# Attention and quantised feed-forward on one core: the head outputs change layout through DRAM instead of through TensorE transposes

## The chip, the cores and the metric

The kernel runs on one core of one Trainium2 chip. The metric is the device time of one execution in microseconds (us). The engines are named as the profile names them: PE is TensorE (PEld its weight loads), DVE is VectorE, ACT is ScalarE, POOL is GpSimd, SP is SyncE, whose queue issues every DMA of this kernel.

## The reference

For each of 8 batches of 1024 rows of 256 numbers (all float32): an attention with 16 query heads, 4 key/value heads and a head size of 16, a residual, a layer norm; then a feed-forward on int8 (one scale for the whole activation, so it starts only when every batch is through the attention), bias, residual, layer norm. What matters here is the attention:

```python
xn = x * rsqrt(mean(x*x) + EPS) * norm_w
q, k, v = xn @ w_q, xn @ w_k, xn @ w_v          # q and k times a rope table
scores = einsum('brknd,bkmd->brknm', q5, k) / sqrt(16), causal
p = softmax(scores)
s = einsum('brknm,bkmd->brknd', p, v)            # back to (batch, 1024, 256)
x = layernorm(x + (x + s @ w_o))
```

## The kernel before, in words

A batch is worked off in 4 units of 4 heads, and a unit in 12 steps of a table (`STEPS_OF_UNIT`): the 1024 queries of the unit are two chunks of 512, the first chunk has 4 key tiles of 128, the second 8. So a batch has 48 steps. In one step PE computes the transposed scores of the four heads of the next step (`scores_t`, into a ring of three PSUM banks `ps_t`), ACT takes their exp into `prob`, POOL masks the diagonal tiles (`mask`), and PE multiplies by the values (`times_v`) into the single bank `ps_o`, all four heads side by side: 32 partitions a head, of which 16 are the head's output and one (number 16) is the softmax denominator. The row maxima that the exp needs are found beforehand by a second product of queries and keys: 39 "maximum banks" a unit (`bank`), which PE fills in a ring of three PSUM banks `ps_m` and DVE reduces. They run ahead: from step 8 of a unit the banks of the unit after the next are filled, so from step 32 those of the next batch. At step 8 of each unit PE transposes the finished maxima (job "max", L517); ACT copies them, and three small DMAs (L425) bring them into row 96 to 98 of the query stack `qst`, where `scores_t` of the next unit needs them, from PE's step 11 on.

Everything else is a "job" with a step of its own (table `JOBS`), done by PE at the end of that step in the one PSUM bank `ps_j`, and read by DVE at the start of the next step or by ACT two steps on. Those that matter here:

- "out" (8 a batch): ACT copies `ps_o` to `o_sb` (`read_output`, L763), PE transposes it in four 128x128 pieces (L523), DVE takes the reciprocals of the denominators (L899) and multiplies by them into `s_sb`, rows by model columns (L902).
- "sT" (4 a batch): PE transposes two tiles of `s_sb` again (four pieces, L530), ACT copies them to `sT` (L724).
- "wo" (4 a batch): PE multiplies `sT` by `w_o` (L536), DVE adds the residual and takes statistics (L908 to L919).

The jobs "xT", "kv", "q", "vT" prepare the next batch in steps 13 to 27. Its queries and keys are split into three bfloat16 parts (ACT and POOL, `PART_STEPS` 22 to 30), stored to DRAM (`store_parts`, L400) and loaded back as stacks of 96 rows (`load_k`, `load_q`, L407). `load_q(half)` loads two units with twelve DMAs.

The order of each engine is written out by hand: all five go through the same 48 steps, and the number of maximum banks in a step comes from `banks_at`, which shares a stretch's banks over its steps by a room that counts the step's score columns, `PE_ROOM` of its job and `DVE_ROOM` of the job before. SP's queue is one list a batch (function `batch` under `block.sync`), in which a DMA whose wait has not come holds back all behind it.

At the end of the last batch the last two "wo" jobs have to wait for the last "out" and "sT"; then come the last layer norm, the maximum over all rows, and the feed-forward.

## Time and profile before

| | us |
|---|---|
| median of 3 runs | 1248.49 (1245.96 to 1254.57) |
| profiled execution | 1249.05 |
| its span, first to last instruction | 1246.9 |

| engine | busy us | share of the span |
|---|---|---|
| PE | 1146.2 | 92% |
| PEld | 498.5 | 40% |
| DVE | 1012.1 | 81% |
| ACT | 914.6 | 73% |
| POOL | 421.1 | 34% |

A batch in the middle takes 132 to 133 us. In the timeline a row is: start, length, engine, line, operation, output and inputs, how many instructions were merged (x), and in brackets how long the engine sat idle before it and what ended that. The recorded length of a matmul has a modelled tail, so two neighbours overlap; the distance from one start to the next is what it takes on PE. In a row of windows stand the stretch, its length, the busy time of PE, PEld, DVE, ACT and POOL with their instructions, PE's granted clock (1.00 is 2.4 GHz, 0.50 is 1.2 GHz), the mean busy share of the 16 DMA engines and GB/s.

### The profile page before, as it was taken

To read this page: it belongs to the slowest core of one execution; us is meant where nothing else is said; L and a number is where in the kernel's file an instruction comes from. 1 tells how busy PE (TensorE), PEld (TensorE's weight loads), DVE (VectorE), ACT (ScalarE), POOL (GpSimd) and SP (SyncE) were. 2 spreads that over 40 slices of the span, in tenths; PEclk is the share of its full clock that TensorE was granted. 3 is DMA by queue.
4 is the path that set the end of the run, shared out by engine and by line. 5 is a ranking of instruction groups with operands and counts; after the bars stand their busy time and mean duration, and the time that the engine had idled before them with its cause. 6 is when DMAs were issued, how large, how long until landed. Compare 5 with 4: busy or idle time off the path is not lost.

```text
span 1246.9 us, 23552 instructions
## 1 busy us (share of the span) xinstructions
PE 1146.2 (92%) x7461; PEld 498.5 (40%) x7461; DVE 1012.1 (81%) x3194; ACT 914.6 (73%) x2134; POOL 421.1 (34%) x631
## 2 busy tenths in 40 slices
PE   5499989999999999999999999999999999988664
PEld 2123433444344434543354434543454335334442
DVE  5588778888888888888888887888888888953898
ACT  4147767788777877687778777787768776876797
POOL 2013432235223521443223522352244321223586
PEclk9569999999999999999999999999999999999665
DMA  3732460305130343006120603033300611000123
GB/s 109 160 52 69 149 128 9 45 2 104 39 53 2 65 78 53 2 14 129 27 28 2 115 28 51 2 68 75 53 2 16 127 30 25 2 2 1 34 102 135
DMA packets 45818, 68.23 MB, mean 55 GB/s; under 512 B 10240, under 2 KB 27392, under 8 KB 45696
## 3 DMA queue, kind: packets, MB, share of 16 engines
q1 hardware_dynamic: 45696, 66.74, 26.1%
q8 instruction: 60, 0.98, 0.4%
q14 instruction: 62, 0.51, 0.2%
HBM read 41.81 MB, written 24.12 MB: 53 GB/s over the span
## 4 chain that ended last, share of the span: by engine, by line
PE 73%; POOL 6%; issue 6%; DVE 5%; DMA 4%; ACT 3%; SPq 2%; POOLq 0%; ACTq 0%; DVEq 0%
PE ps_o L585 21%; PE ps_t L567 19%; PE ps_m L553 18%; PE ps_j L536 4%; PE ps_j L508 3%; POOL qkv L1206 3%; PE ps_j L523 2%; ACT prob L754 2%; PE ps_j L503 2%; DMA scratch<-parts 2%; DMA qst<-max_rows 1%; DVE masked L937 1%; PE ps_j L530 1%; PE ps_j L497 1%; POOL z_rstd L1156 1%
## 5 line engine op out<-in xcount | busy, mean ns | idle before, releaser
L754 ACT ACTIVATE prob<-ps_t 128x512 f32<-128x512 f32 (+3 forms) x1536 | 686.9, 496 | 246.1 <-PE ps_t L567 242.0
L937 DVE CUSTOM_DVE_ANT_0 masked<-ps_m,causal 128x128 bf16<-128x128 f32 (+3 forms) x1024 | 446.9, 486 | 77.2 <-PE ps_m L553 70.3
L567 PE MATMUL ps_t<-qst,kst 99*128 99x512 bf16 (+3 forms) x1536 | 480.0, 330 | 8.4 <-DMA qst<-max_rows 6.5
L553 PE MATMUL ps_m<-kst,qst 96*128 96x512 bf16 (+3 forms) x1536 | 453.4, 336 | 23.8 <-DMA qst<-scratch 18.4
L941 DVE TENSOR_REDUCE maxes<-ps_m 128x1 f32<-128x512 f32 x512 | 331.6, 685 | 54.5 <-PE ps_m L553 49.6
L1171 POOL TENSOR_SCALAR_AFFINE_SELECT prob<-prob 128x512 f32<-128x512 f32 x256 | 163.1, 637 | 583.6 <-ACT prob L754 583.6
L585 PE MATMUL ps_o<-prob,vst 128*32 128x512 f32 (+3 forms) x3072 | 328.6, 500 | 4.0 <-ACT o_sb L763 2.7
L553 PEld LDWEIGHTS ps_m<-kst,qst 96*128 96x128 bf16 x1536 | 140.4, 98 | 285.2 <-DVE maxes L937 92.8
L567 PEld LDWEIGHTS ps_t<-qst,kst 99*128 99x128 bf16 x1536 | 147.8, 98 | 185.4 <-ACT prob L754 109.2
L585 PEld LDWEIGHTS ps_o<-prob,vst 128*32 128x32 f32 x3072 | 61.5, 108 | 130.9 <-issue 84.8
L937 DVE DVE_READ_ACCUMULATOR2_ANT maxes<- 128x1 f32 x1024 | 84.9, 83 | 0.0
L1127 POOL TENSOR_TENSOR rest<-qkv,parts 128x512 f32<-128x512 f32 x42 | 48.7, 1159 | 39.5 <-ACT parts L739 39.4
L536 PE MATMUL ps_j<-w_o_sb,sT 128*128 128x256 f32 x240 | 57.2, 381 | 0.1
L508 PE MATMUL ps_j<-xnT,w_q_sb 128*128 128x512 f32 x116 | 54.5, 592 | 0.0
L1133 POOL TENSOR_TENSOR parts<-rest,parts 128x512 bf16<-128x512 f32 x42 | 48.7, 1160 | 16.5 <-ACT parts L745 16.5
L1206 POOL TENSOR_TENSOR qkv<-rows,bias_sb 128x512 f32<-128x512 f32 x32 | 46.1, 1468 | 11.0 <-DVE s_sb L1059 11.0
L536 PEld LDWEIGHTS ps_j<-w_o_sb,sT 128*128 128x128 f32 x240 | 44.7, 189 | 9.3 <-ACT sT L724 2.6
L657 PE MATMUL ps_t<-ident,xnT 128*128 128x128 f32 x96 | 22.3, 378 | 21.9 <-ACT xnT L850 21.6
L908 DVE SCALAR_TENSOR_TENSOR resid<-rows,ps_j 128x512 f32<-128x512 f32 x30 | 20.6, 687 | 26.1 <-PE ps_j L536 26.1
L769 ACT ACTIVATE rows<-resid,shift,rstd 128x256 f32<-128x256 f32 x62 | 37.1, 605 | 5.2 <-POOL shift L1160 5.2
L763 ACT ACTIVATE o_sb<-ps_o 128x512 f32<-128x512 f32 x64 | 38.9, 607 | 2.3 <-PE ps_o L585 2.3
L523 PE MATMUL ps_j<-ident,o_sb 128*128 128x128 f32 x256 | 38.5, 272 | 0.8 <-ACT o_sb L763 0.8
(133 smaller groups left out, 891.4 us busy)
## 6 DMA issues: line engine op xcount, KB each, us to landing
qst<-scratch SPq DMA_DIRECT2D x192, 128.0 KB, 5.6
scratch<-parts SPq DMA_DIRECT2D x15, 768.0 KB, 5.8
rows<-in_L_attn_x_dram SPq DMA_DIRECT2D x8, 1024.0 KB, 8.5
kst<-scratch SPq DMA_DIRECT2D x48, 128.0 KB, 4.3
out_dram<-prob SPq DMA_DIRECT2D x8, 512.0 KB, 2.9
scratch<-parts SPq DMA_DIRECT2D x10, 384.0 KB, 4.0
out_dram<-s_sb SPq DMA_DIRECT2D x4, 512.0 KB, 2.9
out_dram<-resid SPq DMA_DIRECT2D x4, 512.0 KB, 2.9
```

What stands on the lines that cost most here:

```text
L508: last = pe.matmul(bank_, w_q_sb[:, h, half * P:(half + 1) * P], xnT[:, h, c * CHUNK:(c + 1) * CHUNK], start=h == 0, stop=h == HALVES - 1)
L523: last = pe.transpose(bank_[:, t * P:(t + 1) * P], o_sb[:, t * P:(t + 1) * P], ident[:, :])
L536: last = pe.matmul(bank_[:, t * DM:(t + 1) * DM], (xnT[:, h, i * 2 * P:] if tail else sT[:, h])[:, t * P:(t + 1) * P], w_o_sb[:, h], start ...
L553: last = pe.matmul(ps_m[:, g, n * length:(n + 1) * length], qst[u // 2][0:KROWS, NKV * (u % 2) + j, qt * P:(qt + 1) * P], kst[par][0:KROWS ...
L567: pe.matmul(ps_t[:, i % RING, q0:CHUNK], kst[par][:, head, kt * P:(kt + 1) * P], qst[u // 2][:, NKV * (u % 2) + head, c * CHUNK + q0:(c + ...
L585: last = pe.matmul(ps_o[VW * j:VW * (j + 1), q0:CHUNK], vst[par][:, kt, j], prob[:, n % 3, j, q0:CHUNK], start=kt == 0, stop=kt == 4 * c + 3)
L754: act.activation(prob[:, n % 3, head, q0:CHUNK], ps_t[:, i % RING, q0:CHUNK], ACT.Exp, scale=DH ** -0.5).then_inc(exped, 1)
L937: last = dve.tensor_tensor_reduce(masked[:, i % 2, m * length:(m + 1) * length], view[:, m, :], causal[:, CHUNK - length:CHUNK], 1.0, NEG, ...
L941: last = dve.tensor_reduce(table[:, :, 0:1], view, AX.X, ALU.max)
L1127: pool.tensor_tensor(rest[:, cols], qkv[:, sec % 2, cols], parts[:, sec % 2, 0, cols], ALU.subtract).then_inc(rest_done, 1)
L1171: pool.affine_select(out=block_, in_=block_, compare_op=ALU.is_ge, fill=0.0, base=0, pattern=[[0, NKV], [1, P]], channel_multiplier=-1).th ...
L1206: pool.tensor_tensor(y_bias[:, i].rearrange("p (t n) -> p t n", t=2), rows[:, g, 2 * i:2 * i + 2], bias_sb[:, :].unsqueeze(1).broadcast_to ...
```

## The change

The jobs "out" and "sT" are gone. `read_output` now alternates between two halves of `o_sb`. SP stores each copy as it is, heads by queries, to a DRAM tensor `outputs` (`store_output`, 128 rows of 2 KB). From there the 16 rows of each of eight heads are fetched straight into `sT`, which now holds the whole batch in the layout that "wo" needs (`fetch_outputs`, 128 rows of 2 KB). The denominators go a way of their own, four times a batch (k = 0 to 3, one half of the heads and one chunk each): `fetch_denoms` brings 8 rows of 512 as a tile of 128x32, DVE inverts it (`invert`, at the end of steps 22, 31, 45 and 5), `store_inverse` writes it to DRAM, and the second half of `fetch_outputs` reads it back repeated over the 16 rows of a head; POOL multiplies (`join`, 128x512, at steps 28, 40, 1 and 10). "wo" moves from steps 4, 7, 10, 12 to 4, 6, 12, 14 of the next batch and waits for `joined`. `load_q` is called for one unit at a time, at four places. The remaining jobs have no bank of their own any more: `ps_m` has four banks, and banks and jobs go through them in PE's order (`ENTRIES`, `PLACE`), each waiting for the reader of the entry four places before. In the last batch all four "wo" come after the loop, and for k = 3 DVE takes the reciprocals of the fetched denominators itself, 256 columns at a time.

```diff
+JRING = 4
-OUT_STEPS = 2, 6
-ST_STEPS = 3, 5, 9, 11
-WO_STEPS = 4, 7, 10, 12
+WO_STEPS = 4, 6, 12, 14
-SUMSQ_STEP = 3
-RMS_STEP = 7
-SCALE_STEPS = [8, 9, 14, 16]
+SUMSQ_STEP = 1
+RMS_STEP = 5
+SCALE_STEPS = [9, 11, 14, 16]
+INVERT_STEPS = [22, 31, 45, 5]
+JOIN_STEPS = [28, 40, 1, 10]
-LN_STEP = 13
+LN_STEP = 15
-        ps_m = ctx.enter_context(nc.psum_tensor("ps_m", [P, RING, CHUNK], F32))
+        ps_m = ctx.enter_context(nc.psum_tensor("ps_m", [P, JRING, CHUNK], F32))
-        ps_j = ctx.enter_context(nc.psum_tensor("ps_j", [P, CHUNK], F32))
+        def ring_bank(kind, b, i):
+            return ps_m[:, PLACE[kind, b, i] % JRING]
...
+            def store_output(i, b):
+                u, c = divmod(i, 2)
+                sp.wait_ge(o_read, b * 8 + i + 1)
+                sp.dma_start(outputs[b % 2, u, :, c * CHUNK:(c + 1) * CHUNK], o_sb[:, i % 2]).then_inc(o_stored[i % 2], 16)
+            def heads_of(k, b):
+                h, c = divmod(k, 2)
+                return outputs[b % 2, 2 * h:2 * h + 2, :, c * CHUNK:(c + 1) * CHUNK].rearrange("u (j d) n -> (u j) d n", d=VW)
+            def fetch_denoms(k, b):
+                h, c = divmod(k, 2)
+                sp.wait_ge(o_stored[c], b * 64 + 32 * h + 32)
+                if b or k:
+                    sp.wait_ge(inverse_out, 16 * (b * 4 + k))
+                sp.dma_start(denoms[:, :], heads_of(k, b)[:, DH].rearrange("a (g w) -> a g w", g=16)).then_inc(denoms_in, 16)
+            def store_inverse(k, b):
+                sp.wait_ge(inverted, b * 4 + k + 1)
...
+                sp.dma_start(inverses.rearrange("a (g w) -> (a g) w", g=16), denoms[:, :]).then_inc(inverse_out, 16)
+            def fetch_outputs(k, b, inverse):
...
+                sp.dma_start(sT[:, h, cols], heads_of(k, b)[:, 0:DH]).then_inc(s_in, 16)
+                source = heads_of(k, b)[:, DH:DH + 1]
+                if inverse:
+                    sp.wait_ge(inverse_out, 16 * (b * 4 + k) + 16)
+                    source = inverses.unsqueeze(1)
+                sp.dma_start(denom_inv[:, :], source.broadcast_to([8, DH, CHUNK])).then_inc(s_in, 16)
...
-                load_q(1, b)
+                load_q(2, b)
+                if not first:
+                    store_output(7, b - 1)
+                load_q(3, b)
+                if not first:
+                    fetch_denoms(3, b - 1)
...
+                store_output(0, b)
+                if not first:
+                    store_inverse(3, b - 1)
+                    fetch_outputs(3, b - 1, True)
                 load_max(1, b)
...
+                store_output(1, b)
+                store_output(2, b)
+                fetch_denoms(0, b)
                 load_max(2, b)
+                store_inverse(0, b)
                 if not last:
                     store_parts(0, b + 1)
+                store_output(3, b)
+                fetch_outputs(0, b, True)
+                if not last:
                     load_k(b + 1, 1 - par)
                     store_parts(1, b + 1)
+                fetch_denoms(1, b)
+                if not last:
                     wait_apart(sp, pv_done, b * STEPS + 2 * UNIT_STEPS)
                     load_q(0, b + 1)
+                store_output(4, b)
+                store_inverse(1, b)
                 load_max(3, b)
+                fetch_outputs(1, b, True)
                 if not last:
                     store_parts(2, b + 1)
+                    load_q(1, b + 1)
...
+            def invert(k, b):
+                dve.wait_ge(denoms_in, b * 64 + 16 * k + 16)
+                dve.reciprocal(denoms[:, :], denoms[:, :]).then_inc(inverted, 1)
...
+            def join(k, b):
+                h, c = divmod(k, 2)
+                cols = slice(c * CHUNK, (c + 1) * CHUNK)
+                pool.wait_ge(s_in, b * 128 + 32 * k + 32)
+                pool.tensor_tensor(sT[:, h, cols], sT[:, h, cols], denom_inv[:, :], ALU.mult).then_inc(joined, 1)
...
+            dve.wait_ge(s_in, NB * 128)
+            for half in range(2):
...
+                dve.reciprocal(denom_inv[:, at], denom_inv[:, at]).then_inc(inverted, 1)
...
+                dve.tensor_tensor(sT[:, 1, cols], sT[:, 1, cols], denom_inv[:, at], ALU.mult).then_inc(joined, 1)
```

How the order moves, first on SP's queue, in the second half of a batch, where the next batch's parts are stored (L400; L424 in the change) and its key and query stacks loaded (`kst`, `qst` from `scratch`). Before:

```order
L400 DMA scratch<-parts 64x3072
L407 DMA kst<-scratch 16x4x1024 x6
L400 DMA scratch<-parts 128x3072
L407 DMA qst<-scratch 16x4x1024 x12
L425 DMA qst<-max_rows 1x32x128 x3
```

and now:

```order
L466 DMA inverses<-denoms 128x32
L424 DMA scratch<-parts 64x3072
L446 DMA outputs<-o_sb 128x512
L477 DMA sT<-outputs 128x1x512
L482 DMA denom_inv<-inverses 128x1x512
L431 DMA kst<-scratch 16x4x1024 x6
L424 DMA scratch<-parts 128x3072
L459 DMA denoms<-outputs 128x1x32
L431 DMA qst<-scratch 16x4x1024 x6
```

Three transfers of 256 KB now stand between the first store of the parts and the keys, one small one ahead of the queries, and the twelve loads of queries are six here.

On PE, from the transpose of the maxima at step 8 of a batch (`max_parts`) to the first scores of the next unit (the first `ps_t` of 512 columns after it). Before:

```order
L517 MATMUL ps_j<-ident_bf,max_parts 96x128
L567 MATMUL ps_t<-qst,kst 128x256
L553 MATMUL ps_m<-kst,qst 128x256 x2
...
L585 MATMUL ps_o<-prob,vst 32x512 x4
...
L530 MATMUL ps_j<-ident,s_sb 128x128 x4
L567 MATMUL ps_t<-qst,kst 128x128
L553 MATMUL ps_m<-kst,qst 128x384
...
L585 MATMUL ps_o<-prob,vst 32x384 x4
...
L553 MATMUL ps_m<-kst,qst 128x512 x2
...
L536 MATMUL ps_j<-w_o_sb,sT 128x256 x4
L567 MATMUL ps_t<-qst,kst 128x512 x2
```

and now:

```order
L622 MATMUL ps_m<-ident_bf,max_parts 96x128
L659 MATMUL ps_t<-qst,kst 128x256
L645 MATMUL ps_m<-kst,qst 128x256 x2
...
L677 MATMUL ps_o<-prob,vst 32x512 x4
L645 MATMUL ps_m<-kst,qst 128x384
...
L659 MATMUL ps_t<-qst,kst 128x128 x2
L677 MATMUL ps_o<-prob,vst 32x384 x4
...
L645 MATMUL ps_m<-kst,qst 128x512
L659 MATMUL ps_t<-qst,kst 128x512
```

One "sT" (L530) and one "wo" (L536) no longer stand in this stretch, and `banks_at` puts 1536 columns of maximum banks fewer into it (2560 against 4096).

## Rows read from the trace of the kernel before

**Rows 1.** The page, part 1: busy us, share of the span, instructions.

```profile
PE 1146.2 (92%) x7461; PEld 498.5 (40%) x7461; DVE 1012.1 (81%) x3194; ACT 914.6 (73%) x2134; POOL 421.1 (34%) x631
```

**Rows 2.** Windows, one whole batch from the middle.

```profile
302.90:435.80 132.90, 131.78 (x900) 57.23 (x892) 113.57 (x371) 103.93 (x251) 45.67 (x70) 1.00 0.26 46
```

**Rows 3.** Timeline of PE around one "out" job: start, length, instruction.

```profile
306.90 0.38 PE L553 MATMUL ps_m<-kst,qst 96*128 96x512 bf16 x1
307.12 0.60 PE L523 MATMUL ps_j<-ident,o_sb 128*128 128x128 f32 x4
307.55 0.38 PE L567 MATMUL ps_t<-qst,kst 99*128 99x512 bf16 x1
```

**Rows 4.** Lines of PE: count, busy us, mean ns, idle before and what ended it.

```profile
L553 PE MATMUL ps_m<-kst,qst 96*128 96x512 bf16 (+3 forms) x1536 | 453.4, 336 | 23.8 <-DMA qst<-scratch 18.4
...
L517 PE MATMUL ps_j<-ident_bf,max_parts 128*96 128x128 bf16 x32 | 7.2, 226 | 4.9 <-POOL max_parts L1147 4.9
```

**Rows 5.** Lines of DVE that the change removes.

```profile
L902 DVE TENSOR_TENSOR s_sb<-ps_j,denom_inv 128x256 f32<-128x256 f32 x64 | 27.2, 424 | 2.2
...
L899 DVE RECIPROCAL denom_inv<-ps_j 128x16 f32<-128x16 f32 x64 | 16.0, 250 | 22.1 <-PE ps_j L523 22.1
```

**Rows 6.** Timeline of SP in one batch: start, time to issue, DMAs.

```profile
289.44 0.49 SPq L400 DMA_DIRECT2D scratch<-parts  x1
...
302.91 5.46 SPq L407 DMA_DIRECT2D qst<-scratch  x12
```

**Rows 7.** Landing of the sixth query load in two batches, and PE's first bank.

```profile
L407 SPq DMA_DIRECT2D qst<-scratch x1: 426/426/426, 305.1 to 305.1; - x1
...
DMA to landing us min/median/max: 5.3/5.3/5.3
...
310.57 0.27 PE L553 MATMUL ps_m<-kst,qst 96*128 96x128 bf16 x2
...
L407 SPq DMA_DIRECT2D qst<-scratch x1: 1346/1346/1346, 438.1 to 438.1; - x1
...
DMA to landing us min/median/max: 6.6/6.6/6.6
...
444.76 0.27 PE L553 MATMUL ps_m<-kst,qst 96*128 96x128 bf16 x2 [0.34 <-DVE maxes L937]
```

**Rows 8.** Windows: before the key loads, in the query loads, in four x loads.

```profile
289.00:293.80 4.80, 4.80 (x33) 2.33 (x33) 4.57 (x15) 3.97 (x10) 3.86 (x6) 1.00 0.40 85
302.90:316.00 13.10, 12.72 (x88) 4.63 (x81) 11.08 (x44) 10.11 (x24) 4.51 (x8) 1.00 0.84 123
140.00:155.00 15.00, 15.00 (x88) 6.32 (x87) 10.34 (x29) 11.47 (x27) 10.83 (x13) 1.00 0.92 306
```

**Rows 9.** A wait of PE in the timeline, and the window behind it.

```profile
748.99 0.39 PE L567 MATMUL ps_t<-qst,kst 99*128 99x512 bf16 x1 [1.56 <-DMA qst<-max_rows]
...
750.70:753.30 2.60, 2.60 (x9) 0.84 (x7) 1.38 (x2) 1.53 (x3) 0.48 (x1) 0.50 0.00 0
```

**Rows 10.** Timeline of the maxima of unit 1 and landing of their DMAs.

```profile
641.49 0.22 PE L517 MATMUL ps_j<-ident_bf,max_parts 128*96 128x128 bf16 x1
642.74 1.78 SPq L425 DMA_DIRECT2D qst<-max_rows  x3
...
DMA to landing us min/median/max: 1.8/1.8/1.9
...
646.77 1.89 PE L536 MATMUL ps_j<-w_o_sb,sT 128*128 128x256 f32 x8
648.50 0.60 PE L567 MATMUL ps_t<-qst,kst 99*128 99x512 bf16 x2
```

**Rows 11.** Timeline of the attention's end, and a DMA row of the page.

```profile
1143.19 0.60 ACT L763 ACTIVATE o_sb<-ps_o 128x512 f32<-128x512 f32 x1 [2.30 <-PE ps_o L585]
...
1146.77 3.72 PE L536 MATMUL ps_m<-w_o_sb,xnT 128*128 128x256 f32 x16 [0.25 <-ACT xnT L724]
...
out_dram<-s_sb SPq DMA_DIRECT2D x4, 512.0 KB, 2.9
```

More of the change, by code:

```diff
@@ L178, in jobs_of, with job_ring @@
                 found[n] = kind, i, b + of, of & 1
-        if last and n in LAST_STEPS:
-            assert n not in found
-            found[n] = *LAST_JOBS[LAST_STEPS.index(n)], b, 0
-    return found
+    return found
+def job_ring():
+    entries = []
+    for i in range(NMB + FIRST_LEAD):
+        entries.append(("bank", 0, i))
+        if i == NMB + 3:
+            entries.append(("max", 0, 0))
+    for b in range(NB):
+        jobs = jobs_of(b, b == 0, b == NB - 1)
+        for n in range(STEPS):
+            for slot in banks_at(n, b == 0):
+                for i in slot:
+                    over, i = divmod(i, UNITS * NMB)
+                    if b + over < NB:
+                        entries.append(("bank", b + over, i))
+            if n in jobs:
+                kind, i, of, _ = jobs[n]
+                entries.append((kind, of, i))
+    return entries
+ENTRIES = job_ring()
+PLACE = {entry: at for at, entry in enumerate(ENTRIES)}
 def attention_ffn(nc, x, w_q, w_k, w_v, w_o, norm_w, w8, wscale, bias, rope, out):
@@ L547, in bank @@
                     pe.wait_ge(q_in[u], b * 96 + 96)
-                g = i % RING
-                if i >= RING or not (isinstance(b, int) and b == 0):
-                    pe.wait_ge(bank_read, b * UNITS * NMB + i - RING + 1)
+                ring = ring_bank("bank", b, i)
+                wait_place("bank", b, i)
                 for n, j in enumerate(heads):
-                    last = pe.matmul(ps_m[:, g, n * length:(n + 1) * length],
+                    last = pe.matmul(ring[:, n * length:(n + 1) * length],
                                      qst[u // 2][0:KROWS, NKV * (u % 2) + j, qt * P:(qt + 1) * P],
@@ L760, in read_output @@
                 act.wait_ge(pv_done, b * STEPS + u * UNIT_STEPS + (4, UNIT_STEPS)[c])
-                if not (isinstance(b, int) and b == 0 and i == 0):
-                    act.wait_ge(full["out"], b * 8 + i)
-                act.activation(o_sb[:, :], ps_o[:, :], ACT.Copy).then_inc(o_read, 1)
+                n = b * 4 + i // 2
+                if n:
+                    act.wait_ge(o_stored[c], 16 * n)
+                act.activation(o_sb[:, i % 2], ps_o[:, :], ACT.Copy).then_inc(o_read, 1)
             def normalise(b, t, half=0):
@@ L1190, in batch @@
                             split_max(b + 1, 0)
+                    if n in JOIN_STEPS:
+                        k = JOIN_STEPS.index(n)
+                        if k < 2:
+                            join(k, b)
+                        elif not first:
+                            join(k, b - 1)
                     if not last:
```

167 lines of the change are left out of this document (87 added, 80 removed).

## Prediction

> **What bounds the kernel now.** I read the busy shares first, then windows of one batch, then PE's timeline, then the chains of waits in SP's and PE's timelines. The shares show PE at 92%, DVE at 81%, ACT at 73% [rows 1]; in a batch from the middle PE is busy 131.78 of 132.90 us at the full clock, DVE 113.57, ACT 103.93 [rows 2]. A busy PE need not be PE at its peak, so the starts have to be looked at: a matmul of 512 bfloat16 columns is recorded with 0.38 us, but the next one starts 0.22 us later [rows 3], which is 512 columns at 2.4 GHz. So PE is fed without gaps and is the bound, and what is taken off it shortens the batch by its distance from start to start, not by its recorded length. The Trainium skill ("Perfetto Trace Analysis", Identifying the Most-Contended Engine) says that matmul busy time does not tell how near PE is to its limit, and that the busy share of the weight loads does; that is 40% here, so by it PE would have room. The spacing of the starts disagrees, and it decides; the page's reading is a rival below.
>
> Two chains run at the same pace as PE, and they are what the gain can be lost to. **The first**: from the store of the next batch's first parts to the last of the six query loads of its unit 0. SP issues that store at 289.44 and the queries from 302.91 [rows 6]; the sixth query load, issued at 305.1, takes 5.3 us and so lands at 310.4, and PE's first bank of the next batch starts at 310.57. A batch later the sixth load, issued at 438.1, lands 6.6 us later at 444.7, and the bank starts at 444.76 after a wait [rows 7]. (The row names DVE there; DVE's reader was long done, the load is what came just before.) So at step 32 PE arrives at the moment at which the queries land. **The second**: the maxima of a unit, from PE's transpose to the scores. For unit 1: transposed at 641.49, the three DMAs issued from 642.74 to 644.52, the last landed at 645.8, and PE is there only at 648.50 [rows 10]: 2.7 us of slack.
>
> **The change, part by part.**
>
> *Transposes removed.* A group of four takes 307.55 - 307.12 = 0.43 us of PE [rows 3]. There are 64 groups of "out" and 32 of "sT", the same form. PE is the bound for 88 of them: 7 in batch 0, 12 in each of batches 1 to 6, 9 in the first half of batch 7. 88 x 0.43 = 37.8 us less. In the second half of batch 7 no banks are left and PE is not the bound.
>
> *DVE and ACT.* DVE loses 8 x (0.25 + 0.42) = 5.4 us a batch [rows 5] and gets four reciprocals of 128x32, by the row of 128x16 between 0.25 and 0.5 each. Neither it nor ACT is the bound [rows 2]; nothing is counted.
>
> *One ring of four.* Banks waited 23.8 us in all, of which 18.4 for queries [rows 4]; the rest, 5.4 us, is the most that a deeper ring can give back on the rows that name a wait. Jobs that ACT reads hold a place until two steps later, and four places are little more than a step, so some of it is lost again. I take 3 us less (bounds 0 and 5).
>
> *Step 32.* PE arrives earlier than before by the two "out" groups of steps 26 and 30, 0.87 us, while its queries follow from part stores that ACT and POOL finish at steps 24 to 26; so these 0.87 us are a wait now. And the chain gets longer: one store and two fetches of 128 rows of 2 KB stand ahead of the key loads. A row of 2 KB costs one DMA engine 0.10 us by the x loads (306 GB/s at a share of 0.92 is 20.8 GB/s an engine) and 0.22 us by the query loads (123 GB/s at 0.84, 9.2 GB/s an engine) [rows 8]. 3 x 128 rows on 16 engines are 24 rows each: 2.4 to 5.4 us. Of the 4.8 us before the key loads 60% are idle, 2.9 us [rows 8], and hide as much. Left over: 0 to 2.5 us. I take 0.9, nearer to the lower end, since the new rows spread over 128 partitions as the x loads do. Against this PE had waited 4.9 us over 14 places for POOL's part of the maxima [rows 4], 0.35 each; after a stall at step 32 that wait at its end is gone, 0.4. Net 0.87 + 0.9 - 0.4 = 1.4 us a batch, seven times: 9.8 us more (bounds 3.3 and 21).
>
> *The clock.* After a wait of 1.56 us the granted clock was 0.50, which is 1.2 GHz, for the stretch 750.70 to 753.30 [rows 9]: 2.6 us in which PE did 1.3 us worth, about 1.5 us with the edges. The new stalls of 1.8 us are of that size. I count it in half of the seven: 5.3 us more (bounds 0 and 10.5).
>
> *Step 11.* From the transpose of the maxima to the scores PE needed 7.0 us; it loses one "sT" (0.43), one "wo" (648.50 - 646.77 = 1.73) [rows 10] and, by the order, 1536 columns of banks (0.66 at 0.22 per 512 [rows 3]), 2.8 us together against 2.7 of slack. So it now arrives as the maxima land: 0.3 us a batch, 2 us more (bounds 0 and 4).
>
> *Denominators.* At step 5 DVE inverts those of the batch before, fetched behind all twelve query loads of the batch's start. A step takes 132.9 / 48 = 2.8 us [rows 2]; SP's loads begin when the last values of the batch before are multiplied, in step 0, so 2 to 3 us in; twelve took 13 us from issue to landing (the second window [rows 8]), so the denominators come after about 17 to 18 us, and step 5 ends after 6 x 2.8 = 16.6. DVE may wait 1 to 2 us. Four places of the ring ahead of DVE cover about that. 1 us more over all (bounds 0 and 4). The other three inversions stand four to six steps behind the copy whose denominators they take, 11 us or more, against a store and a fetch of 2.9 us each [rows 11].
>
> *POOL* gets four joins of 128x512 a batch, 1.2 us each by its own operations of that size, at steps where it stands idle (it is busy 45.67 of 132.90 [rows 2]); behind the join of step 1 waits the mask of step 2, whose exp ends later than the join. Nothing is counted.
>
> *Batch 0.* The four last x loads ran in 140 to 155 [rows 8], just ahead of the first parts' store; they now follow the load of unit 1's maxima, a unit (12 steps) earlier. An estimate: 2 us less (bounds 0 and 4).
>
> *The end.* Before, ACT's last copy began at 1143.19 and the last "wo" pair at 1146.77, 3.6 us on [rows 11]. Now: copy 0.6, store 2.9, two fetches 3.4 (2.9 [rows 11] and one more issue of 0.49 [rows 6]), a reciprocal of 256 columns (between 0.25, the whole row of 16 columns, and 4.0, the same per column [rows 5]; I take 1.0), multiply 0.42: 8.3 us, and a second half behind it. I take 6 us more. But two "wo" and two "sT" leave the last steps, up to 4.3 us; as ACT's exps limit there, I take 3 less. Net 3 more (bounds 0 and 9).
>
> **Sum**, against the profiled execution of 1249.05 (span 1246.9): -37.8 - 3 + 9.8 + 5.3 + 2 + 1 - 2 + 3 = -21.7, so 1227.4; the median of the runs is 0.6 lower. I predict **1227**.
>
> **Rivals.**
>
> *The fetches use half of the DMA engines.* Their source has an outermost dimension of 8 (two units of four heads). If only 8 engines carry them, these have 8 + 16 + 16 = 40 rows each before the keys: 3.9 to 9.0 us, less 2.9 hidden: 1.0 to 6.1 us late. At 3 us late a batch loses 0.87 + 3 - 0.4 + 1.5 (clock, now every time) = 5.0 us, 35 in seven instead of 15: 1247, no change. The Trainium skill ("DMA: Bandwidth & Descriptors", Rules for kernel authors) states that an outermost dimension below 16 confines a DMA to that many engines at most; no row here shows it, since every load before has 16 or 128 outermost. [...] Chance 0.17.
>
> *The same place, slower than before.* If in addition each row costs what a query row costs, the queries land 6.1 us late; 0.87 + 6.1 - 0.4 + 1.5 = 8.1 us a batch, 56 instead of 15: 1268. It is slower by over 1% from about 5 us of lateness on. For it: nothing hides PE at step 32, all of it is paid. Against it: x loads move rows at half that cost. Chance 0.06.
>
> *PE is not the bound.* Then the transposes were hidden and nothing moves: 1249. The starts 0.22 us apart speak against it. Chance 0.04.
>
> **How the numbers follow.** The forecast has 0.73. Its bounds: at the low end 1249 - 37.8 - 5 + 3.3 - 2 = 1208; at the high end step 32 costs (0.87 + 2.5 - 0.4 + 1.5) x 7 = 31.5, the end 9, the rest 5: 1249 - 37.8 + 45.5 - 2 = 1255. All of it at one end is unlikely, and the first rival reaches from about 1233 upwards; 8 in 10 are 1210 to 1247. Within 1% (1236 to 1261) is about what a measurement of this kernel can't tell from no change. Faster by more: 0.73 less the forecast's upper part, 0.05, with 0.02 of the first rival's lower part: 0.70. Slower by more: 0.06 and 0.01. The rest, 0.23, is the same.
>
> **What would show it.** PE's starts: a batch of about 128 us (132.9 - 5.2 + 1.4 to 2.2 less the ring), still at clock 1.00 but for a dip behind step 32. A wait of PE before the first bank of the next batch, on queries, of about 1.8 us in each of seven batches; no more than 0.5 us before the scores of unit 1. DVE's reciprocal of step 5 with a short idle before it and PE not stopping there. The end, from ACT's last copy to the feed-forward, 6 us longer. I am wrong if PE's waits per batch grow by more than 3 us, if they stand at another place (POOL's joins holding masks, jobs holding places of the ring), or if the step-32 wait stays below half a microsecond.

## The result and the profile after

The changed kernel takes **1257.1 us** (median of 20 runs, 1247.9 to 1266.9); the kernel before, in 20 runs beside it, 1248.2. The ratio is 1.0065, with a 95% interval of 1.0047 to 1.0083. The forecast of 1227 was wrong, and 1257 lies outside its range. The profiled execution has a span of 1255.1 us, before 1246.9: 8.2 more. The loop over the batches, up to the last multiplication of values, ends 4.4 us earlier (1138.7, before 1143.1); what follows is 12.6 us longer (116.4, before 103.8).

Page, part 1, of after, to be held against [rows 1]:

```profile
PE 1121.1 (89%) x7077; PEld 462.0 (37%) x7077; DVE 985.6 (79%) x3101; ACT 890.9 (71%) x2102; POOL 459.0 (37%) x662
```

PE lost 384 matmuls and 25.1 us of busy time, but its share fell from 92% to 89%: it stands still more than before. Where it does so, the lines of PE show, to be held against [rows 4]:

```profile
L645 PE MATMUL ps_m<-kst,qst 96*128 96x512 bf16 (+3 forms) x1536 | 455.9, 341 | 39.3 <-issue 22.5 <-DMA qst<-scratch 15.3 <-DVE maxes L1010 0.8
L622 PE MATMUL ps_m<-ident_bf,max_parts 128*96 128x128 bf16 x32 | 7.8, 244 | 8.3 <-POOL max_parts L1240 8.0 <-DVE maxes L1010 0.3
L630 PE MATMUL ps_m<-w_o_sb,sT 128*128 128x256 f32 x256 | 62.9, 391 | 9.8 <-DVE sT L1115 9.0 <-POOL sT L1264 0.8
```

The banks (L645) wait 22.5 us in seven waits whose releaser the profile doesn't name ("issue"), a row that the kernel before doesn't have; the last projections (L630) wait 9.0 us, once. Each of the seven is step 32 of a batch. PE's timeline in the batch from 342.4 on:

```profile
437.71 0.33 PE L659 MATMUL ps_t<-qst,kst 99*128 99x384 bf16 x1
441.42 0.37 PE L645 MATMUL ps_m<-kst,qst 96*128 96x128 bf16 x2 [3.39 <-issue]
```

and the sixth query load, issued at 436.1, to be held against [rows 7]:

```profile
L431 SPq DMA_DIRECT2D qst<-scratch x1: 427/427/427, 436.1 to 436.1; - x1
...
DMA to landing us min/median/max: 5.2/5.2/5.2
```

It lands at 441.3, and the bank starts at 441.42: the unnamed releaser is this load. SP's timeline, to be held against [rows 6], shows what stands ahead of it:

```profile
417.64 0.49 SPq L424 DMA_DIRECT2D scratch<-parts  x1
418.18 0.58 SPq L446 DMA_DIRECT2D outputs<-o_sb  x1
418.86 1.25 SPq L477 DMA_DIRECT2D sT<-outputs  x1
420.16 0.80 SPq L482 DMA_DIRECT2D denom_inv<-inverses  x1
421.67 2.67 SPq L431 DMA_DIRECT2D kst<-scratch  x6
424.45 0.36 SPq L424 DMA_DIRECT2D scratch<-parts  x1
424.91 0.59 SPq L459 DMA_DIRECT2D denoms<-outputs  x1
433.89 2.65 SPq L431 DMA_DIRECT2D qst<-scratch  x6
```

From the parts' store to the queries' issue it takes 16.25 us, where [rows 6] have 13.47. Windows of after: the whole batch, to be held against [rows 2]; the stretch ahead of the key loads and the key loads [rows 8]; PE's stall and what follows it [rows 9]; the last fetches and the last projections, both behind the loop.

```profile
342.40:478.00 135.60, 129.87 (x853) 52.79 (x852) 110.38 (x360) 101.88 (x248) 50.53 (x74) 0.97 0.35 77
417.60:421.60 4.00, 4.00 (x26) 1.78 (x25) 3.97 (x14) 3.56 (x9) 3.10 (x4) 1.00 0.70 152
421.60:431.60 10.00, 9.99 (x65) 3.75 (x64) 7.43 (x20) 7.48 (x17) 5.63 (x6) 1.00 0.91 204
436.00:441.40 5.40, 2.03 (x14) 0.52 (x7) 3.08 (x11) 2.45 (x6) 2.30 (x6) 0.92 0.96 148
441.40:443.00 1.60, 1.58 (x11) 0.44 (x11) 0.51 (x4) 0.49 (x1) 0.00 (x0) 0.50 0.00 0
443.00:445.00 2.00, 2.00 (x14) 0.80 (x7) 0.51 (x4) 0.34 (x1) 0.00 (x0) 0.50 0.00 0
445.00:447.00 2.00, 2.00 (x12) 0.96 (x13) 1.91 (x9) 1.43 (x5) 0.63 (x1) 0.50 0.00 0
447.00:449.00 2.00, 2.00 (x16) 0.70 (x8) 0.79 (x5) 0.66 (x4) 0.00 (x0) 0.92 0.04 8
...
1145.75:1147.75 2.00, 0.00 (x0) 0.00 (x0) 0.00 (x0) 0.72 (x2) 1.83 (x4) 0.83 0.52 200
...
1152.20:1158.50 6.30, 6.22 (x16) 4.75 (x16) 3.77 (x8) 0.00 (x0) 0.00 (x0) 0.59 0.00 0
```

Three things are to be read there. After the stall of 3.4 us PE is fully busy from 441.4 to 447.0, but at a granted clock of 0.50 (1.2 GHz): 5.6 us in which it does 2.8 us worth. The key loads run at a DMA share of 0.91 for 10 us; in the kernel before they took 7.5, as its window shows:

```profile
426.70:434.20 7.50, 7.50 (x52) 3.15 (x50) 5.98 (x18) 4.72 (x12) 4.83 (x6) 1.00 0.92 174
```

And the two last fetches, alone on the queue, use 0.52 of the sixteen DMA engines.

The end of the attention, to be held against [rows 11]:

```profile
1138.74 0.60 ACT L848 ACTIVATE o_sb<-ps_o 128x512 f32<-128x512 f32 x1 [1.33 <-PE ps_o L677]
1139.36 0.32 SPq L446 DMA_DIRECT2D outputs<-o_sb  x1
...
1143.52 0.59 SPq L477 DMA_DIRECT2D sT<-outputs  x1
...
1144.15 0.58 SPq L482 DMA_DIRECT2D denom_inv<-outputs  x1
...
1148.88 1.75 DVE L1112 RECIPROCAL denom_inv<-denom_inv 128x256 f32<-128x256 f32 x1 [3.91 <-DMA denom_inv<-outputs]
1150.67 1.48 DVE L1115 TENSOR_TENSOR sT<-sT,denom_inv 128x256 f32<-128x256 f32 x1
...
1152.21 6.22 PE L630 MATMUL ps_m<-w_o_sb,sT 128*128 128x256 f32 x16 [9.03 <-DVE sT L1115]
```

From ACT's copy to the last pair of projections 13.5 us pass, before 3.6; and the pair takes 6.22 us instead of 3.72: PE had stood still for 9 us, and the clock is 0.50 when it starts.

### The profile page after: what moved, and what is told of

The parts are those of the page before. It is cut to its first block, busy times and chain, and to the rows that moved or that the text cites. A ratio compares the mean times of both kernels' runs of the same rounds, so it can differ in the third digit from the quotient of the medians.

```text
span 1255.1 us, 22845 instructions
## 1 busy us (share of the span) xinstructions
PE 1121.1 (89%) x7077; PEld 462.0 (37%) x7077; DVE 985.6 (79%) x3101; ACT 890.9 (71%) x2102; POOL 459.0 (37%) x662
## 4 chain that ended last, share of the span: by engine, by line
PE 66%; issue 8%; ACT 7%; POOL 6%; DVE 6%; DMA 4%; SPq 2%; ACTq 0%; POOLq 0%; DVEq 0%
PE ps_o L677 20%; PE ps_t L659 17%; PE ps_m L645 17%; ACT prob L838 4%; PE ps_m L630 4%; PE ps_m L613 4%; POOL qkv L1313 3%; PE ps_m L608 2%; DVE masked L1010 1%; DMA qst<-max_rows 1%; ACT junk L785 1%; PE ps_m L602 1%; DMA denom_inv<-inverses 1%; POOL z_rstd L1249 1%; SPq L491 1%
## 5 line engine op out<-in xcount | busy, mean ns | idle before, releaser
L838 ACT ACTIVATE prob<-ps_t 128x512 f32<-128x512 f32 (+3 forms) x1536 | 677.5, 498 | 264.9 <-PE ps_t L659 262.9
L1010 DVE CUSTOM_DVE_ANT_0 masked<-ps_m,causal 128x128 bf16<-128x128 f32 (+3 forms) x1024 | 447.0, 485 | 116.3 <-PE ps_m L645 112.3
L659 PE MATMUL ps_t<-qst,kst 99*128 99x512 bf16 (+3 forms) x1536 | 488.1, 334 | 9.7 <-DMA qst<-max_rows 5.5
L645 PE MATMUL ps_m<-kst,qst 96*128 96x512 bf16 (+3 forms) x1536 | 455.9, 341 | 39.3 <-issue 22.5
L677 PE MATMUL ps_o<-prob,vst 128*32 128x512 f32 (+3 forms) x3072 | 335.8, 509 | 7.8 <-ACT o_sb L848 3.6
L645 PEld LDWEIGHTS ps_m<-kst,qst 96*128 96x128 bf16 x1536 | 145.9, 100 | 291.1 <-issue 102.7
L630 PE MATMUL ps_m<-w_o_sb,sT 128*128 128x256 f32 x256 | 62.9, 391 | 9.8 <-DVE sT L1115 9.0
L630 PEld LDWEIGHTS ps_m<-w_o_sb,sT 128*128 128x128 f32 x256 | 49.9, 197 | 19.3 <-DVE sT L1115 9.4
L613 PE MATMUL ps_m<-xnT,w_q_sb 128*128 128x512 f32 x120 | 56.4, 592 | 0.0
L1264 POOL TENSOR_TENSOR sT<-sT,denom_inv 128x512 f32<-128x512 f32 x31 | 39.3, 1268 | 28.5 <-DMA denom_inv<-inverses 28.5
L982 DVE SCALAR_TENSOR_TENSOR resid<-rows,ps_m 128x512 f32<-128x512 f32 x32 | 22.0, 687 | 33.4 <-PE ps_m L630 33.4
L1211 POOL TENSOR_TENSOR xn<-rows,inv_rms 128x512 f32<-128x512 f32 x32 | 33.3, 1043 | 22.5 <-PE ps_m L602 20.8
## 6 DMA issues: line engine op xcount, KB each, us to landing
rows<-in_L_attn_x_dram SPq DMA_DIRECT2D x8, 1024.0 KB, 10.2
```

Of the source, the lines that this page charges most:

```text
L613: last = pe.matmul(bank_, w_q_sb[:, h, half * P:(half + 1) * P], xnT[:, h, c * CHUNK:(c + 1) * CHUNK], start=h == 0, stop=h == HALVES - 1)
L630: last = pe.matmul(bank_[:, t * DM:(t + 1) * DM], sT[:, h, at:at + P], w_o_sb[:, h], start=h == 0, stop=h == HALVES - 1)
L645: last = pe.matmul(ring[:, n * length:(n + 1) * length], qst[u // 2][0:KROWS, NKV * (u % 2) + j, qt * P:(qt + 1) * P], kst[par][0:KROWS, j ...
L659: pe.matmul(ps_t[:, i % RING, q0:CHUNK], kst[par][:, head, kt * P:(kt + 1) * P], qst[u // 2][:, NKV * (u % 2) + head, c * CHUNK + q0:(c + ...
L677: last = pe.matmul(ps_o[VW * j:VW * (j + 1), q0:CHUNK], vst[par][:, kt, j], prob[:, n % 3, j, q0:CHUNK], start=kt == 0, stop=kt == 4 * c + 3)
L838: act.activation(prob[:, n % 3, head, q0:CHUNK], ps_t[:, i % RING, q0:CHUNK], ACT.Exp, scale=DH ** -0.5).then_inc(exped, 1)
```

## The experiments

The theory: the transposes' gain is there, and three things take it back. The next batch's queries land late, because the new fetches are in the way; PE then runs at half clock; and the end is a longer chain. Against it stood the ring, POOL's joins, and the bare bytes. All ratios are to the kernel before in the same session; its medians in the four sessions were 1248.2 (after), 1250.6 (e1, e3, e4, e5), 1248.0 (e2, e6, e7, e9) and 1245.7 (e10, e11, on another chip), so that a difference of medians across sessions can be off by some us. "Stalls" is the sum of PE's seven waits at step 32 (from the start of the last score matmul ahead of the bank to the bank), "half clock" the time in the loop with a granted clock of 0.50 (counted from 12 us after the first scores), "loop ends" the end of the last multiplication of values, "end" the time from the last multiplication of values to PE's spread of the largest absolute value; these four are from the one profiled execution of each, whose time can differ from the median (e1's took 1234.1 us, e11's 1213.8).

| kernel | median us | ratio, 95% | stalls | half clock | loop ends | end |
|---|---|---|---|---|---|---|
| before | 1248.2 | 1 | 4.6 | 6.8 | 1143.1 | 14.1 |
| after | 1257.1 | 1.0047 to 1.0083 | 24.8 | 44.4 | 1138.7 | 26.4 |
| e1_behind | 1228.7 | 0.979 to 0.987 | 6.0 | 20.5 | 1116.5 | 25.8 |
| e2_one_pair | 1226.7 | 0.981 to 0.986 | 8.6 | 0 | 1108.9 | 24.7 |
| e3_fill | 1239.3 | 0.987 to 0.994 | 26.2, filled | 3.4 | 1120.9 | 25.4 |
| e4_ring | 1242.6 | 0.991 to 0.996 | 4.4 | 3.4 | 1135.3 | 14.1 |
| e5_sixteen | 1236.2 | 0.984 to 0.991 | 14.1 | 10.2 | 1116.3 | 22.9 |
| e6_last_transposed | 1250.8 | 0.999 to 1.005 | 24.8 | 37.5 | 1137.3 | 18.9 |
| e7_behind_sixteen | 1215.6 | 0.973 to 0.979 | 6.1 | 0 | 1100.2 | 22.2 |
| e9_all | 1210.5 | 0.967 to 0.973 | 5.5 | 0 | 1098.0 | 18.9 |
| e10_bias_last | 1216.8 | 0.969 to 0.977 | 6.6 | 10.2 | 1107.4 | 17.8 |
| e11_pair_last | 1221.5 | 0.975 to 0.981 | 8.6 | 0 | 1104.3 | 17.8 |

**The place on the queue.** e1_behind:

```diff
-                store_output(3, b)
-                fetch_outputs(0, b, True)
                 if not last:
                     load_k(b + 1, 1 - par)
                     store_parts(1, b + 1)
-                fetch_denoms(1, b)
-                if not last:
                     wait_apart(sp, pv_done, b * STEPS + 2 * UNIT_STEPS)
                     load_q(0, b + 1)
+                store_output(3, b)
+                fetch_outputs(0, b, True)
                 store_output(4, b)
+                fetch_denoms(1, b)
...
-INVERT_STEPS = [22, 31, 45, 5]
-JOIN_STEPS = [28, 40, 1, 10]
+INVERT_STEPS = [22, 35, 45, 5]
+JOIN_STEPS = [34, 41, 1, 10]
```

> The changed kernel, but on SP's queue the key loads, the store of the second parts and the six first query loads now come ahead of the batch's outputs 3 and 4, the first two fetches of outputs and the second fetch of denominators; the inversion and the joins that hang on them are 4, 6 and 1 steps later. Nothing else is changed. Theory (what stands ahead of the key loads makes the queries of the next batch late, PE stalls 3.5 us at step 32 and then runs at half clock): the stall falls from 3.5 to 0.5-1.2 us, the dip of the clock with its 2.85 us goes, so 7 x (2.6 + 2.85) = 38 us less than the changed kernel's 1257: 1219, bounds 1212 to 1228. Rival (the time went to the ring of four, to POOL's joins or to the end of the attention): the stall shrinks but the time stays above 1245.

One more transfer changes its place, outside these lines: the loads of the maxima of unit 3 stand one place earlier, ahead of the store of the inverted denominators. 1228.7: 28 us less than after, the stalls down to 6.0. The rival (ring, joins or the end) falls: order alone, with the same bytes, brings most of it, while PE's waits for POOL's masks and joins stay at 3 us (3.0, in after 3.1). It is 10 us short of the theory's 1219 and just outside its bounds; the waits of the profiled execution name where new losses arose:

```profile
PE ps_t L658 <- DMA qst<-max_rows: 10.3, 10, 2.0
...
PE ps_m L644 <- issue: 3.6, 5, 1.5
```

Ten waits for the loads of the maxima, 10.3 us instead of 5.5 in after, and 20.5 us at half clock, none of them behind step 32. Four of the ten last 1.5 to 2.0 us, and the four stretches at half clock begin about 1 us behind the ends of just these four. Each of the four is a wait for the third of three loads, which landed 3.4 to 3.8 us after its issue, where the median is 1.8. The first of them was issued at 494.9; the window of PE's wait for it, and the window of the wait that [rows 9] show in the kernel before:

```profile
496.50:498.80 2.30, 0.32 (x4) 0.02 (x2) 1.18 (x4) 0.45 (x2) 2.30 (x3) 1.00 0.00 0
...
747.00:749.00 2.00, 0.44 (x4) 0.11 (x2) 1.37 (x6) 0.53 (x2) 0.64 (x1) 1.00 0.00 0
```

The DMA engines stand idle in both (share 0.00), and the kernel before, which has none of the new transfers, waits so twice for over 1.4 us, so that it happens without the new transfers. Why a third load lands late now and then stays open. e2_one_pair then moved only the pair of fetches:

```diff
                 store_output(3, b)
-                fetch_outputs(0, b, True)
                 if not last:
                     load_k(b + 1, 1 - par)
...
                     load_q(0, b + 1)
+                fetch_outputs(0, b, True)
                 store_output(4, b)
...
-JOIN_STEPS = [28, 40, 1, 10]
+JOIN_STEPS = [34, 40, 1, 10]
```

> The changed kernel with one place of SP's queue altered: the two fetches of the first outputs (values and inverted denominators, 128 rows of 2 KB each) come behind the six query loads instead of ahead of the key loads, and POOL's join of them 6 steps later. The store of output 3 stays ahead of the key loads, the second denominators ahead of the queries. Theory (these two fetches alone carry the lateness: 2 x 16 rows of 0.084 us on each of eight engines are 2.7 us, and the key loads were 2.6 us late): the stall at step 32 falls from 3.5 to 0.7-1.5 us, the time to 1228-1236. Rival (the store of output 3 and the many small rows of the denominators share the blame): the stall stays at 2 us or more, the time at 1238-1248.

1226.7, a little below the range and as good as moving all of them: the pair carries the lateness. The store and the denominators ahead of the loads cost nothing that the time shows; the stalls sum to 8.6 us with them and to 6.0 without, 0.4 a batch. The key loads take 7.0 to 8.2 us from first issue to last landing, as before (7.2 to 7.9); in after 9.6 to 10.8.

**The number of engines.** e5_sixteen leaves every transfer in its place, and gives sT another order of rows (the fetch of the denominators and the store of their inverses are turned round in the same way, outside these lines):

```diff
-  return outputs[b % 2, 2 * h:2 * h + 2, :, c * CHUNK:(c + 1) * CHUNK].rearrange("u (j d) n -> (u j) d n", d=VW)
+  return outputs[b % 2, 2 * h:2 * h + 2, :, c * CHUNK:(c + 1) * CHUNK].rearrange("u (j d) n -> d (u j) n", d=VW)
...
-                sp.dma_start(w_o_sb[:, h], w_o[half]).then_inc(w_in, 16)
+                sp.dma_start(w_o_sb[:, h], w_o[half].rearrange("(a d) n -> d a n", d=DH)).then_inc(w_in, 16)
...
-                sp.dma_start(denom_inv[:, :], source.broadcast_to([8, DH, CHUNK])).then_inc(s_in, 16)
+                sp.dma_start(denom_inv[:, :], source.broadcast_to([DH, 8, CHUNK])).then_inc(s_in, 16)
```

> The changed kernel with the rows of sT in another order (the row within a head outermost, 16 of them, instead of the 8 heads; the projection's weight rows are loaded in the same order), so that the access patterns of the fetches of outputs and denominators start with a dimension of 16 instead of 8. Order and size of all transfers stay. Theory A (the fetches run on half of the DMA engines, which then carry 40 rows where the others carry 8): the fetch at the end of the attention, alone on the queue, uses a share near 1.0 instead of 0.52 and takes 1.5 us less; the key loads land 1 to 1.7 us earlier, the stall at step 32 falls from 3.5 to about 2 us, the dip behind it gets shorter; 7 x 2 to 3 us plus 2 at the end: 1234 to 1241. Theory B (the bytes ahead of the key loads cost, on however many engines): the stall stays above 3 us and the time at 1252 to 1257.

1236.2, and the stalls are 2.0 us each instead of 3.5, as theory A has it. A window inside its last two fetches, to be held against 0.52 and 200 GB/s in after:

```profile
1120.80:1122.60 1.80, 1.67 (x7) 1.07 (x6) 1.32 (x6) 0.00 (x0) 0.00 (x0) 0.93 0.94 275
```

The share rose from 0.52 to 0.94, with the same bytes: the fetches had used 8 of the 16 engines. The bytes a second rose less, from 200 to 275: an engine moved 275 / (0.94 x 16) = 18 GB/s when sixteen were at work. By the after window each of the eight had moved 200 / (0.52 x 16) = 24 GB/s, 0.085 us for a row of 2 KB; so a fetch of 128 rows keeps eight engines busy for 16 x 0.085 = 1.4 us, and the pair for 2.7, which is what the key loads were late (10.1 against 7.5).

e7_behind_sixteen has both edits.

> Both edits at once: the transfers behind the queries, and the fetches on sixteen engines. If both cure the same lateness at step 32, the second adds only what it saves at the end of the attention (2 to 3 us) and in the few stalls over 1 us that were left: 1223 to 1228. If they cure different losses, their gains add (28 and 21 us): 1208 to 1212.

1215.6, between the two, and 11 us less than e2 in the same session: the second edit does more than shorten the end. The waits that e1 had left over, in e7:

```profile
PE ps_t L658 <- DMA qst<-max_rows: 5.9, 9, 1.7
...
PE ps_m L644 <- issue: 4.1, 5, 1.1
```

The maxima's loads are waited for 5.9 us instead of 10.3, and the half clock is gone in the profiled execution. That is not shown to be the second edit's doing: it hangs on the late third loads, and waits of over 1.4 us for one stand once in e7, four times in e1, twice in the kernel before, and three times each in e5 and e11, also on sixteen engines. What does go with the sixteen engines are PE's waits for POOL's masks: 0.7 us in e5, e7, e9, e10 and e11, and 1.9 to 4.8 in the five with eight (2.2 in e1, 4.8 in e2). Between the profiled executions of e2 and e7, 11.2 us apart and neither with half clock in the loop, the masks make 4.1, the end 2.5, the stalls 2.5 and the loads of the maxima 2.0.

**The clock.** e3_fill keeps PE at work during the stall:

```diff
+                ring = ring_bank("bank", b, i)
+                wait_place("bank", b, i)
+                if i == 0 and b:
+                    for n in range(FILL):
+                        pe.matmul(ring, qst[1][0:KROWS, 0, 0:P], kst[1 - par][0:KROWS, 0, 0:CHUNK], start=True, stop=True)
                 if i % NMB == 0:
                     if u == 0:
                         pe.wait_ge(k_in, b * 96 + 96)
```

> The changed kernel, with 15 more matmuls of 512 columns in each batch but the first, written into the bank of the next batch's first maxima just before PE waits for its keys and queries (the bank is overwritten by the real ones). They fill 3.3 us at the full clock, the length of the stall. Theory (half of the loss at step 32 is the clock that falls to 0.50 after the stall, not the stall): the queries land when they did, PE waits under 0.7 us, and the granted clock stays at 1.00 behind it: 7 x 2.85 = 20 us less, 1237, bounds 1230 to 1243. Rival (the clock is no loss of its own: what follows the stall waits for the same transfers anyway): the time stays at 1253 to 1258.

1239.3: 17.8 us less than after (20 by the ratios), and the loop ends 17.8 us earlier, with useless work added and the queries no earlier: from the parts' store to the landing of the sixth query load 23.4 us pass on average behind the first batch in both. In six batches the bank follows the filling within 0.5 us; in one PE still waited 2.3 us, and the clock fell there. Timeline and windows of e3, to be held against the stall and the windows behind it in after:

```profile
432.15 3.40 PE L643 MATMUL ps_m<-kst,qst 96*128 96x512 bf16 x15
435.42 0.27 PE L649 MATMUL ps_m<-kst,qst 96*128 96x128 bf16 x2
```

```profile
435.40:437.00 1.60, 1.60 (x15) 0.55 (x15) 0.51 (x4) 0.49 (x1) 0.00 (x0) 1.00 0.00 0
437.00:439.00 2.00, 2.00 (x20) 0.92 (x17) 1.89 (x13) 1.65 (x5) 0.64 (x1) 1.00 0.00 0
```

The clock is 1.00 where it was 0.50. The half clock is a loss of its own, 18 us, nearly as large as the stalls. It is not peculiar to one execution: the mean granted clock of a whole execution is 0.930 to 0.940 in the 20 runs of after and 0.949 to 0.953 in the seven of e3.

**The ring alone**, in the kernel before, with its transposes. e4_ring gives every job and every bank its place by their order on PE:

```diff
-        ps_m = ctx.enter_context(nc.psum_tensor("ps_m", [P, RING, CHUNK], F32))
+        ps_m = ctx.enter_context(nc.psum_tensor("ps_m", [P, JRING, CHUNK], F32))
...
-        ps_j = ctx.enter_context(nc.psum_tensor("ps_j", [P, CHUNK], F32))
...
-                        job(kind, i, of, par ^ other, before)
+                        wait_place(kind, of, i)
+                        job(kind, i, of, par ^ other, None, ring_bank(kind, of, i))
```

> The kernel before, with its single bank for jobs and its ring of three for maxima put together into one ring of four; output transposes and everything else as before. It gives the change's second part alone. By the prediction: 3 us less than before, bounds 0 and 5 (1243 to 1249). Rival (a job that ACT or DVE reads late holds a place that maxima need, so the shared ring costs): 3 to 15 us more, 1251 to 1263, with PE waiting for DVE's or ACT's readers behind jobs.

1242.6, 8 us less (5 to 11 by the interval): the rival (jobs that hold places and cost 3 to 15 us) falls, and the prediction's bound of 5 was too low.

**The end.** e6_last_transposed, PE's part of it (ACT's and DVE's parts are those of the kernel before):

```diff
             b = NB - 1
             pe.wait_ge(bank_read, NB * UNITS * NMB)
-            for i in range(4):
+            wait_read(pe, "out", 0, 0)
+            job("out", 1, 0, 0, None, banks_a[2])
+            job("wo", 0, b, 1, None, banks_b[0])
+            job("sT", 0, 0, 0, None, banks_a[1])
+            for i in range(1, 4):
                 job("wo", i, b, 1, None, banks_b[i])
```

> The changed kernel, but in the last batch the outputs 5 and 7 take the way of the kernel before: four transposes each, reciprocal and multiply out of PSUM by DVE, four transposes back, one copy by ACT; the last store and the last two fetches are gone, the projection of the first half runs between these steps. Everything else as in the changed kernel. Theory (the end of the attention costs 10 us of round trip, and 2.5 us more because PE, after 9 us without work, does the last projections at half clock): from the last multiplication of values to the last pair of projections 13.5 us become 5 to 6, that pair takes 3.7 instead of 6.2 us, the time falls by 9 to 11: 1246 to 1248. Rival (the feed-forward waits for something else, such as the normalisation or the largest absolute value): less than 4 us fall, 1253 or more.

1250.8, 6 us less than after (5 by the ratios) instead of 9 to 11. The first half of the expectation held: the last pair of projections starts 5.2 us behind the last multiplication instead of 13.5 and takes 3.6 us. But the end became only 7.5 us shorter (18.9 against 26.4), since something else is late next:

```profile
1146.39 4.93 POOL L1339 TENSOR_TENSOR qkv<-rows,bias_sb 128x512 f32<-128x512 f32 x4
...
1147.61 0.25 DVE L1028 BATCH_NORM_AGGREGATE mean_var<-stats 128x2 f32<-128x6 f32 x2
...
1151.40 0.23 POOL L1271 TENSOR_SCALAR var_eps<-mean_var 128x4 f32<-128x4 f32 x1
```

The last statistics are there at 1147.9, and POOL comes to them at 1151.4, behind its bias additions. e9_all puts the three edits together.

> All three edits: transfers behind the queries, fetches on sixteen engines, and the last batch's outputs 5 and 7 by transposes. By the theory the end of the attention loses 8 to 10 us against the second edit's, all of it on the path: 1214 to 1219. If it gains no more than 3 us over the two edits without it, the end of the attention was covered by something else.

**1210.5**, faster than both kernels: 0.970 (0.967 to 0.973) of before. Its third edit gives 5.1 us over e7, less than the 8 to 10 expected; sixteen engines had already taken 3.5 us off the end. A full batch of it, to be held against [rows 2]:

```profile
333.20:462.40 129.20, 127.35 (x853) 51.85 (x853) 110.27 (x360) 101.69 (x248) 50.57 (x74) 1.00 0.37 81
```

Two last kernels tried what was late next. e10_bias_last moves POOL's four additions behind the second normalisation; e11_pair_last has e2's order of the queue in place of e1's.

> All three edits as before, and one more: POOL adds the feed-forward's bias to the first rows (4 operations, 4.9 us) after the second half's normalisation instead of ahead of it. Theory (with the projections early again, what is late next at the end is the second half's normalisation, which stands behind these four additions; from its last statistics to the start of its first step 3.8 us pass): the time from the last multiplication of values to the spread of the largest absolute value falls from 18.9 to 15 us, the whole by 3 to 4: 1206 to 1208. Rival (the feed-forward's first results then wait for the same additions): 1 us or less.

> As the run beside it, but on SP's queue only the one pair of fetches stands behind the queries (store of output 3 and the second denominators stay where the change put them). Theory (once the fetches use sixteen engines, the store and the denominators ahead of the loads cost under half a microsecond a batch): within 4 us of the run beside it. Rival (every transfer ahead of the key loads costs its share): 5 to 10 us slower than it.

The end got 1.1 us shorter in both, not 3 to 4: a miss, and what holds it next stays open. In time e10 missed too: 1216.8 instead of 1206 to 1208. It is not told apart from e9 (the intervals overlap); its profiled execution spent 10.2 us at half clock, behind one late third load and behind one stall at step 32 of 2.5 us. e11 took 1221.5: its interval lies above that of e9, from another session and chip, and overlaps that of e10 beside it, which is 4.7 us faster by the medians, so that e11's question (within 4 us, or 5 to 10 slower) stays open.

## Why the prediction was wrong

*PE is the bound, and what the transposes are worth: right.* e4 and e9 share the ring and have almost the same stalls (4.4 and 5.5). Between them the loop ends 37.3 us earlier, where 88 x 0.43 = 37.8 was forecast. Without what they differ by in stalls and half clock it is 36.7. The rival that PE is not the bound is out.

*The ring: right in sign, too small.* 8 instead of 3. The bound of 5 counted only the idle time that a row of the banks named; e4 also had less half clock (3.4 against 6.8 us, worth 1.7). The rest has no place that a row shows.

*Step 32 and the clock: the steps that failed.* The place was right, as were the 0.87 us by which PE arrives earlier (26.45 us from its scores of step 24 to those of step 33, 27.33 before). The chain was to get 0.9 us longer, at most 2.5, and got 2.3 longer on average behind the first batch, near the upper bound; the stalls there grew by 3.1 us a batch, more than the 3 that the prediction had named as a sign of being wrong. Two points in the working were wrong. The idle share ahead of the key loads was taken as cover; but the pair is issued at 418.86 and 420.16, the keys at 421.67, so most of its rows run beside the keys, where the share is 0.91. And the rows were spread over sixteen engines, on the argument that they land in 128 partitions; the first rival had it right, with the chance of 0.17 that it got. The price of a row was not the error: 0.085 us, below the lower of the two bounds. The Trainium skill ("DMA: Bandwidth & Descriptors", Rules for kernel authors) says that an outermost dimension below 16 confines a transfer to that many engines at most, on either side of it; the trace agrees, a share of 0.52 at 8 and of 0.94 at 16. The rule was known and no row spoke against it; it deserved more than a fifth of the chance.

The first rival's mechanism held, but not its time of 1247. The stalls grew by 20.1 us in seven batches (12.4 forecast). The clock was to fall in half of the stalls at 1.5 us each, 5.3 us. It fell in all seven, for 37.5 us in all, and 44.4 us at half clock in the whole loop against 6.8 cost (44.4 - 6.8) / 2 = 18.8 us; e3 gives 17.8 for much the same thing (20.5 us of clock regained, its filled stalls 1.4 longer together). [Rows 9] show 2.6 us of half clock behind a wait of 1.56; the whole stretch there is 3.4 us (749.9 to 753.3), and behind the stalls of after it is 3.4 or 6.8. Taken as the usual case, and for half of the stalls, that made the penalty too small. That the wait for POOL's part of the maxima would go was wrong too: 4.9 us became 8.0.

*The end: also failed.* The new chain was to add 6 us (3 net, with work that leaves the last steps), and 12.4 came. The chain was estimated at 8.3 us from ACT's copy to the first product, and took 13.4: the store with its landing 4.2 us instead of 2.9, the fetches 5.4 instead of 3.4 (eight engines again), the reciprocal 1.75 instead of 1.0, the multiplication 1.48 instead of 0.42 (it stood behind an operation of POOL, see the last section). The half clock of the last projections (2.5 us) was not in the sum at all.

*The small terms.* Step 11: nothing (waits for the loads of the maxima 5.5 us, before 6.5), 2 forecast. The denominators: DVE's reciprocals take 0.35 us, within the bounds, and wait once:

```profile
L1026 DVE RECIPROCAL denoms<-denoms 128x32 f32<-128x32 f32 x31 | 10.7, 346 | 21.5 <-DMA denoms<-outputs 21.5
```

That is at 1128.8, in the last batch, where no banks are left for DVE, and no row of PE waits for it: no cost that a row shows. The joins on POOL were counted at nothing; PE's waits of after have two rows for what stands behind or in them:

```profile
PE ps_o L677 <- POOL prob L1271: 2.3, 3, 1.3
...
PE ps_m L630 <- POOL sT L1264: 0.8, 1, 0.8
```

3.1 us, before 0.4: small, but not nothing. Batch 0: from its first scores to the last ones ahead of the next batch's first bank PE needs 90.9 us, 94.7 before; five groups of transposes less there are 2.2, so 1.7 are left for the x loads (2 forecast) and the ring together.

*The sum.* -36.7 for the transposes and -6.0 for the ring (both without stalls and half clock, which are counted for themselves), +20.1 stalls, +18.8 half clock, +12.6 behind the loop: 8.8, against 8.2 between the two spans. The forecast was 30 us too low; 13.5 of that are the clock, 9.4 the end and 7.7 the stalls, the ring gave back 3, and the rest lies in the smaller terms. In the prediction the step's upper end is rounded up (7 x 4.47 is 31.3, not 31.5), which changes nothing.

## What to carry to other kernels

Where a gain shortens the bound engine's way to a point at which it meets a chain of transfers, the chain is the next bound: price each new transfer by the engines that it really uses (the DMA share of a window in which it runs alone) and by where its bytes run, not by where it is issued. A stall of the matrix engine as long as these (2.4 us and more) has to be charged twice, with its length and with the half clock behind it. And work taken off an engine by a round trip through memory comes back wherever nothing is left to hide that trip: at the end of a loop the old way can be kept for the last round alone.

## What was not expected of the hardware

- The clock behind a stall at step 32. In or right behind 13 of the 14 such stalls of after and e6 (2.4 to 4.6 us) the granted clock fell to 0.50; behind the 28 stalls of up to 1.8 us in e1, e2, e7 and e9 it never did. Between the two it went either way: of the four stalls of e5 between 2.0 and 2.6 us two were followed by half clock and two not, of the single ones of 2.3 to 2.6 us in before, e3, e4 and e10 all but that of before. And the four waits of 1.5 to 2.0 us for maxima in e1 all were. So the length of the stall doesn't settle it alone; what PE had done before the stall was not varied.
- The third of three small loads (8 KB each) landed 3.3 to 3.8 us after its issue now and then, the two ahead of it and the median 1.8; in the two windows above the DMA engines stood idle meanwhile. PE waited 1.4 us or more for it four times in e1, twice in before, never in e4.
- Reciprocals on DVE: 0.25 us for 16 columns out of PSUM [rows 5], 0.35 for 32, 1.75 for 256, the same beside an operation of POOL (1.75) and without one (1.74).
- The same multiplication of 128x256 took 1.48 us and, 3.2 us later, 0.43. The slow one ran from 1150.67 to 1152.15 while POOL added biases until 1151.87. In e1, e2, e3, e5 and e7 too, each one that began during such an addition, seven more, ended 0.28 or 0.29 us behind the end of that addition, whether the whole took 0.46 us (e2) or 1.38 (e3), and also where POOL's next addition followed at once; the four others took 0.43. So each time it waited for the one operation of POOL that ran when it came. The reciprocal did not.
